# Frequency convolution in whole groups of eight chunks, in a two-layer sequence block

## The chip, the cores and the metric

The kernel runs on one core of a Trainium2 chip. The metric is the time of one execution on the device, in microseconds (us). TensorE (PE) does the matmuls, and its weight loads have a row of their own (PEld); VectorE (DVE), ScalarE (ACT), GpSimd (POOL) and SyncE (SP, which issues the transfers) work beside it, each through its own queue of instructions in program order. They wait for each other by semaphores.

## The reference

Two equal layers run one after the other on x of shape (4, 512, 128, 64): 4 sequences, 512 time steps, 128 frequencies and 64 channels. One layer, cut to what matters here:

```python
xn = layernorm(x)                        # over all 8192 of frequency x channel
k, v, r = xn @ Wk, xn @ Wv, sigmoid(xn @ Wr)
x = x + (r * scan(decay, k * v)) @ Wo    # "attention"
xn = layernorm(x)
fo = conv1d(xn, freq_W, 3 taps over frequency, 64 -> 64 channels)   # frequency convolution
x = x + gelu(fo + freq_b)
xn = layernorm(x)
to = layernorm(depthwise causal conv over time, 3 taps (xn))        # time convolution
x = x + to
x = x + (gelu(x @ ffn_W1 + ffn_b1) @ ffn_W2 + ffn_b2)               # 64 -> 256 -> 64
```

## The kernel before

A tile is 128 time steps of one sequence, so a layer has 16 tiles and both layers 32. On the chip a tile lies as 64 chunks (CH); a chunk is 128 partitions (two frequencies of 64 channels) by 128 time steps. `xt` holds the tile, and `to` the normalised copy with a zero chunk at either end, since the convolution reads the neighbours. A group (GC) is 8 chunks, so 1024 columns, and NG = 8 groups make a tile; half a group (HC) is 4 chunks or 512 columns, with NH = 16.

Each engine's queue is written out by hand, tile by tile. A tile has three stages: attention, second layernorm and frequency convolution; third layernorm and time convolution; and the feed-forward part. The change touches the first. In step s of it, for s from 0:

- TensorE computes the attention output of group s into `attn_ps` (four matmuls of 256 columns, L730), the convolution of two half groups j = 2s - 3 and 2s - 2 (L765 main, L766 and L768 edges), and then the Gram sums of two halves that are finished (L663, L664), from which the next layernorm takes its mean and variance. In step 1 and step 8 it also has some projections of the next tile (L678, L679).
- VectorE adds the attention output to x (L563), subtracts the mean and multiplies by the inverse deviation (L534, L541) into `z`, and adds finished gelus (`fo`) to x (L573).
- ScalarE applies gain and bias to the 8 chunks of z, into `to` (L298, "affine"), and then does two gelus of 512 columns from PSUM into `fo` (L330).

The main matmul takes a 128 x 128 block of weights that holds the taps within a chunk; two edge matmuls of 64 x 64 add the tap that reaches into the chunk before and the one behind, and run in opposite corners of the array, at the same time. Each matmul of the source shows in the trace as two passes (two instructions). `conv_ps` has two places of one PSUM bank each, `pf[:, 1]`, and so has `fo`, in `mid`. The convolution of half j waits until ScalarE has normalised the chunks up to the neighbour (`z_used`) and until the gelu of half j - 2 has emptied the bank (`fo_done`). When the last Gram sum is there (`gram_done`), VectorE begins the statistics of the time convolution stage (L422). The banks `py` hold the down projection of the feed-forward part and have nothing to do in this stage.

Of the kernel before, what the change touches and what calls it, by code (L numbers as in the profile page):

```python
# [20 lines left out]
ALU = mybir.AluOpType  # L21
ACT = mybir.ActivationFunctionType

P = 128
LAYERS = 2
BATCH, TIME, FREQ, HID = 4, 512, 128, 64
D = FREQ * HID
STATE = 64
CH = D // P
T = 128  # L30
# [3 lines left out]
GC = 8  # L34
NG = CH // GC
HC = GC // 2
# [18 lines left out]
def build(nc, x_in, out, weights):  # L55
# [3 lines left out]
    with ExitStack() as ctx:  # L59
# [42 lines left out]
        rr = wox[0:STATE, :]  # L102
        vlow = diag[0:STATE, 0:T]
        ulast = rows_b[:, 2 * T:3 * T].rearrange("p (c i) -> p c i", i=2)
        fo = mid[:, 0, :, :]
        vecp = z[:, 0, 0:HC + 1, :].rearrange("p a (b c) -> p (a b) c", c=CH)


# [1 line left out]
        pg = ps("pg", [P, 512])  # L110
        pf = ps("pf", [P, 2, 2, 512])
        py = ps("py", [P, 2, 512])
        attn_ps, conv_ps = pf[:, 0], pf[:, 1]
        tap_ps = pf.rearrange("p s a (c t) -> p s (a c) t", t=T)


# [169 lines left out]
        @block.scalar  # L286
        def _(act):
            def halves(s):

                return [(0, HC, 1), (HC, GC, 2)] if s == 0 else [(0, GC, s + 2)]  # L290

            def affine(dst, it, phase, s, scale, bias, also=None, part=None):

                for i0, i1, count in halves(s) if part is None else [(*part, s + 2)]:
                    act.wait_ge(z_ready, (it * 3 + phase) * ZS + count)
                    for i in range(i0, i1):
                        c = GC * s + i
                        last = nc.scalar.activation(dst(i), z[:, s % 2, i, :], ACT.Identity,  # L298
                                                    bias=bias[:, c:c + 1], scale=scale[:, c:c + 1])
                        if also is not None:  # L300
                            last = also(i)
                    if part is None or i1 == GC:
                        last.then_inc(z_used, 1)

            with act.Fori(0, LAYERS) as layer:

                act.wait_ge(w_loaded, (layer + 1) * (N_W_LOADS * 16))
                nc.scalar.activation(cols[0:STATE, 5:6], cols[0:STATE, 4:5], ACT.Exp).then_inc(prep_act, 1)
                act.wait_ge(prep_act, layer * 2 + 1)
                nc.scalar.activation(cols[0:STATE, 6:7], cols[0:STATE, 5:6], ACT.Exp, scale=-1.0).then_inc(prep_act, 1)  # L310

                def gate(ib):

                    act.wait_ge(gate_in, ib + 1)
                    nc.scalar.activation(rr, rr, ACT.Tanh, scale=0.5).then_inc(gate_done, 1)

                gate(layer * (TILES + 1))

                def tile(k, n, b):
                    it = layer * TILES + n  # L320

                    for s in range(NG + 2):
                        if s < NG:
                            affine(lambda i: to[:, 1 + GC * s + i, 1:T + 1], it, 0, s, vec[:, G2], vec[:, B2])
                        for j in (2 * s - 3, 2 * s - 2):
                            if 0 <= j < NH:
                                act.wait_ge(conv_done, it * NH + (j + 1))
                                if j >= 2:
                                    act.wait_ge(x2_done, it * NH + (j - 1))
                                nc.scalar.activation(fo[:, j % 2, :], conv_ps[:, j % 2, :], ACT.Gelu_apprx_tanh,  # L330
                                                     bias=cols[:, 0:1]).then_inc(fo_done, 1)

                    for s in range(NG):

                        if s >= 2:
                            act.wait_ge(to_done, it * NG + (s - 1))
                        affine(lambda i: to[:, 1 + GC * s + i, 1:T + 1], it, 1, s, tap[:, 2], tap[:, 3],
                               lambda i: nc.scalar.activation(tap_ps[:, s % 2, i, 1:T], z[:, s % 2, i, 0:T - 1],  # L338
                                                              ACT.Identity, scale=tap[:, 1, GC * s + i:GC * s + i + 1]))
                        nc.scalar.activation(ulast[:, GC * s:GC * (s + 1), :], z[:, s % 2, :, T - 2:T],  # L340
                                             ACT.Identity).then_inc(u_saved, 1)

                    for s in range(NG + 2):
                        if s < 2:
                            affine(lambda i: z[:, s % 2, i, :], it, 2, s, vec[:, G4], vec[:, B4])
                        if s >= 2:
                            for u in range(4 * (s - 2), 4 * (s - 1)):
                                act.wait_ge(up_done, it * NU + (u + 1))

                                if u >= 2:  # L350
                                    act.wait_ge(down_done, it * NU + (u - 1))
                                nc.scalar.activation(mid[:, u % 2], pf[:, u % 2], ACT.Gelu_apprx_tanh,  # L352
                                                     bias=cols[:, 1 + u % 2:2 + u % 2]).then_inc(mid_done, 1)
                                if u % 2 == 0 and s < NG:
                                    affine(lambda i: z[:, s % 2, i, :], it, 2, s, vec[:, G4], vec[:, B4],
                                           part=(u // 2 % 2 * HC, (u // 2 % 2 + 1) * HC))
                        if s == 4:
                            gate(layer * (TILES + 1) + n + 1)
                tile_loop(act, tile)


        @block.vector
        def _(dve):
# [5 lines left out]
            with dve.Fori(0, LAYERS) as layer:  # L369
# [145 lines left out]
                def tile(k, n, b):  # L515
# [41 lines left out]
                    for s in range(NG + 3):  # L557
                        if s < NG:
                            xg = x[:, GC * s:GC * (s + 1), 1:T + 1]
                            if GC * s % QC == 0:  # L560
                                dve.wait_ge(xt_loaded[GC * s // QC], (it + 1) * 16)
                            dve.wait_ge(attn_done, layer * (TILES * NG + 1) + n * NG + (s + 1))
                            v.tensor_tensor(xg, xg, attn_ps.rearrange("p a (c t) -> p (a c) t", t=T),  # L563
                                            ALU.add).then_inc(x1_done, 1)
                            dve.wait_ge(x1_done, it * NG + (s + 1))
                            if s >= 2:
                                dve.wait_ge(z_used, zs(0, s - 2))
                            normalise(x, GC * s, s, rows_b)
                        for j in (2 * (s - 1) - 3, 2 * (s - 1) - 2):
                            if 0 <= j < NH:  # L570
                                dve.wait_ge(fo_done, it * NH + (j + 1))
                                xh = x[:, HC * j:HC * (j + 1), 1:T + 1]
                                v.tensor_tensor(xh, xh, fo[:, j % 2].rearrange("p (c t) -> p c t", t=T),  # L573
                                                ALU.add).then_inc(x2_done, 1)


                    dve.wait_ge(gram_done, it * 2 + 1)
# [74 lines left out]
        def _(pe):  # L652
# [53 lines left out]
            with pe.Fori(0, LAYERS) as layer:  # L706
# [29 lines left out]
                def tile(k, n, b):  # L736
# [13 lines left out]
                    for s in range(NG + 4):  # L750
# [4 lines left out]
                            attn(s)  # L755
                        if s == 1:
                            project_next(C_A[1])
                        for j in (2 * s - 3, 2 * s - 2):
                            if 0 <= j < NH:

                                pe.wait_ge(z_used, it * (3 * ZS) + min(HC * (j + 1) // GC + 2, ZS))
                                if j >= 2:
                                    pe.wait_ge(fo_done, it * NH + (j - 1))
                                c = 1 + HC * j
                                mm(conv_ps[:, j % 2, :], w_main[:, :], to[:, c:c + HC, 1:T + 1], start=True, stop=False)  # L765
                                mm(conv_ps[0:HID, j % 2, :], w_edge[HID:P, :], to[HID:P, c - 1:c + HC - 1, 1:T + 1],  # L766
                                   start=False, stop=True)
                                mm(conv_ps[HID:P, j % 2, :], w_edge[0:HID, :], to[0:HID, c + 1:c + HC + 1, 1:T + 1],  # L768
                                   start=False, stop=True).then_inc(conv_done, 1)
                        for j in (2 * (s - 2) - 3, 2 * (s - 2) - 2):  # L770
                            if 0 <= j < NH:
                                pe.wait_ge(x2_done, it * NH + (j + 1))
                                for c in range(HC * j, HC * (j + 1)):
                                    last = gram(pg, 0, x, c, c == 0, c == CH - 1)
                    last.then_inc(gram_done, 1)


# [94 lines left out]
```

## Time and profile before

| | |
|---|---|
| median of 3 runs | 6771.7 us (6769.08 to 6774.57) |
| profiled execution | 6769.99 us, its span 6768.2 us |
| PE busy | 6049.3 us, 89% of the span |
| PEld busy | 3293.7 us, 49% |
| DVE busy | 4529.3 us, 67% |
| ACT busy | 4479.1 us, 66% |
| mean granted TensorE clock | 0.95 of 2.4 GHz |

The span reaches from the first to the last instruction of the program. Busy time is a sum over the whole span, and a busy matmul includes the time until its last column has come out, so matmuls overlap each other. A row's times count from the start of the span.

### The profile page before, as it was taken

To read this page: it belongs to the slowest core of one execution; us is meant where nothing else is said; L and a number is where in the kernel's file an instruction comes from. 1 tells how busy PE (TensorE), PEld (TensorE's weight loads), DVE (VectorE), ACT (ScalarE), POOL (GpSimd) and SP (SyncE) were. 2 spreads that over 40 slices of the span, in tenths; PEclk is the share of its full clock that TensorE was granted. 3 is DMA by queue.
4 is the path that set the end of the run, shared out by engine and by line. 5 is a ranking of instruction groups with operands and counts; after the bars stand their busy time and mean duration, and the time that the engine had idled before them with its cause. 6 is when DMAs were issued, how large, how long until landed. Compare 5 with 4: busy or idle time off the path is not lost. (4 is left out here: it accounts for less than half of the span.)

```text
span 6768.2 us, 128617 instructions
## 1 busy us (share of the span) xinstructions
PE 6049.3 (89%) x47852; PEld 3293.7 (49%) x47852; DVE 4529.3 (67%) x7863; ACT 4479.1 (66%) x10040; POOL 74.4 (1%) x151
## 2 busy tenths in 40 slices
PE   8888899888899988998888988898888998889998
PEld 5445544445444555444464555444454444454444
DVE  3777666676667676667647676667676666766676
ACT  2776666776667676667727676667766667766676
POOL 0000000000000000000000000000000000000000
PEclk9999999999999999999999999999999999999999
DMA  3221222211222212222232212222211222112221
GB/s 130 76 59 49 60 66 69 76 51 51 64 69 69 69 49 58 58 69 76 82 92 70 68 46 63 57 69 75 61 49 56 69 69 76 51 51 63 69 69 38
DMA packets 306983, 442.20 MB, mean 65 GB/s; under 512 B 8352, under 2 KB 271008, under 8 KB 271264
## 3 DMA queue, kind: packets, MB, share of 16 engines
q1 hardware_dynamic: 306336, 433.62, 22.1%
q8 instruction: 400, 6.55, 0.4%
q14 instruction: 247, 2.02, 0.1%
HBM read 299.38 MB, written 134.22 MB: 64 GB/s over the span
## 5 line engine op out<-in xcount | busy, mean ns | idle before, releaser
L352 ACT ACTIVATE mid<-pf,cols 128x1024 f32<-128x1024 f32 x1024 | 1130.0, 1107 | 446.4 <-PE pf L804 444.9
L298 ACT ACTIVATE to<-z,vec 128x128 f32<-128x128 f32 x2048 | 816.8, 482 | 826.4 <-DVE z L541 826.4
L298 ACT ACTIVATE to<-z,tap 128x128 f32<-128x128 f32 x2048 | 986.8, 482 | 278.6 <-DVE z L541 278.6
L804 PE MATMUL pf<-xt,w_up 64*128 64x512 f32 x4096 | 1168.0, 638 | 0.0
L820 PE MATMUL py<-mid,w_down 128*64 128x512 f32 x4096 | 1105.3, 618 | 44.7 <-ACT mid L352 44.7
L298 ACT ACTIVATE z<-z,vec 128x128 f32<-128x128 f32 x2048 | 836.1, 482 | 370.8 <-DVE z L541 366.4
L678 PE MATMUL pa<-xa,w_proj 128*128 128x128 f32 x4352 | 972.1, 308 | 12.8 <-issue 7.0
L679 PE MATMUL pa<-xa,w_proj 128*128 128x128 f32 x4352 | 916.5, 295 | 0.0
L663 PE MATMUL pg<-to 128*64 128x65 f32 x4096 | 375.1, 260 | 479.1 <-DVE to L599 478.0
L678 PEld LDWEIGHTS pa<-xa,w_proj 128*128 128x128 f32 x4352 | 742.3, 212 | 75.5 <-issue 37.7
L679 PEld LDWEIGHTS pa<-xa,w_proj 128*128 128x128 f32 x4352 | 735.7, 212 | 0.0
L338 ACT ACTIVATE pf<-z,tap 128x127 f32<-128x127 f32 x2048 | 716.6, 350 | 0.0
L765 PE MATMUL pf<-to,w_main 128*128 128x512 f32 x1024 | 576.5, 644 | 115.8 <-ACT mid L330 80.4
L804 PEld LDWEIGHTS pf<-xt,w_up 64*128 64x128 f32 x4096 | 327.3, 185 | 713.5 <-issue 657.1
L563 DVE TENSOR_TENSOR xt<-xt,pf 128x1024 f32<-128x1024 f32 x256 | 312.3, 1220 | 477.9 <-PE pf L730 475.4
L627 DVE TENSOR_TENSOR xt<-xt,z 128x1024 f32<-128x1024 f32 (+1 forms) x288 | 318.5, 1106 | 433.5 <-ACT z L298 428.7
L541 DVE TENSOR_TENSOR z<-z,rows 128x1024 f32<-128x1024 f32 (+1 forms) x512 | 592.8, 1158 | 16.4
L820 PEld LDWEIGHTS py<-mid,w_down 128*64 128x64 f32 x4096 | 202.6, 135 | 811.4 <-issue 471.3
L663 PEld LDWEIGHTS pg<-to 128*64 128x64 f32 x4096 | 334.6, 170 | 515.8 <-DVE to L599 364.7
L619 DVE SCALAR_TENSOR_TENSOR xt<-py,cols,xt 128x512 f32<-128x512 f32 x512 | 382.5, 747 | 283.3 <-PE py L820 280.2
L599 DVE SCALAR_TENSOR_TENSOR to<-z,tap,to 128x126 f32<-128x126 f32 x2048 | 555.7, 345 | 0.0
L768 PE MATMUL pf<-to,w_edge 64*64 64x512 f32 x1024 | 547.6, 615 | 0.0
(118 smaller groups left out, 8263.1 us busy)
## 6 DMA issues: line engine op xcount, KB each, us to landing
xa<-x_dram SPq DMA_DIRECT2D x68, 1024.0 KB, 6.3
xa<-x_mid_dram SPq DMA_DIRECT2D x68, 1024.0 KB, 6.2
xt<-x_dram SPq DMA_DIRECT2D x64, 1024.0 KB, 6.2
x_mid_dram<-xt SPq DMA_DIRECT2D x64, 1024.0 KB, 5.1
xt<-x_mid_dram SPq DMA_DIRECT2D x64, 1024.0 KB, 6.2
out_dram<-xt SPq DMA_DIRECT2D x64, 1024.0 KB, 5.1
w_proj<-w_proj_dram SPq DMA_DIRECT2D x8, 2072.0 KB, 14.3
w_out<-w_out_dram SPq DMA_DIRECT2D x2, 2048.0 KB, 11.7
```

The lines of the kernel that those rows point to most:

```text
L298: last = nc.scalar.activation(dst(i), z[:, s % 2, i, :], ACT.Identity, bias=bias[:, c:c + 1], scale=scale[:, c:c + 1])
L338: lambda i: nc.scalar.activation(tap_ps[:, s % 2, i, 1:T], z[:, s % 2, i, 0:T - 1], ACT.Identity, scale=tap[:, 1, GC * s + i:GC * s + i + 1]))
L352: nc.scalar.activation(mid[:, u % 2], pf[:, u % 2], ACT.Gelu_apprx_tanh, bias=cols[:, 1 + u % 2:2 + u % 2]).then_inc(mid_done, 1)
L541: v.tensor_tensor(z[:, s % 2, i0:i1], z[:, s % 2, i0:i1], rstd, ALU.mult).then_inc(z_ready, 1)
L599: last = v.scalar_tensor_tensor(out=tg[:, i, 2:T], in0=z[:, g % 2, i, 0:T - 2], scalar=tap[:, 0, c:c + 1], in1=tg[:, i, 2:T], op0=ALU.mult ...
L663: mm(bank[0:H, at:at + H + 1], x[:, c, 1:H + 1], x[:, c, 0:H + 1], start=first, stop=last, **more)
L678: mm(pa[:, 0:T], w_proj[:, c, 0:P], xc, start=c == 0, stop=c == CH - 1, skip_group_check=True)
L679: mm(pa[:, T:2 * T], w_proj[:, c, P:2 * P], xc, start=False, stop=c == CH - 1, skip_group_check=True)
L765: mm(conv_ps[:, j % 2, :], w_main[:, :], to[:, c:c + HC, 1:T + 1], start=True, stop=False)
L768: mm(conv_ps[HID:P, j % 2, :], w_edge[0:HID, :], to[0:HID, c + 1:c + HC + 1, 1:T + 1], start=False, stop=True).then_inc(conv_done, 1)
L804: last = mm(pf[:, u % 2, par, :], w_up[own, k * P:(k + 1) * P], xt[own, HC * j:HC * (j + 1), 1:T + 1], start=True, stop=True)
L820: last = mm(py[HID * par:HID * (par + 1), j % 2, :], w_down[:, k, :], mid[:, u % 2, par, :], start=k == 0, stop=k == 1)
```

## The change

The convolution goes by whole groups. TensorE does group g = s - 2 in step s: two main matmuls, then the edges of the first half, then those of the second. There are two places of two banks: even groups go to `pf[:, 1]`, odd ones to `py`. `fo` now takes all of `mid`, as two places of 1024 columns. ScalarE does one gelu of 1024 columns for a group (L330), VectorE one addition of 1024 columns (L573), for g = s - 3, and TensorE's Gram sums take group g = s - 4.

```diff
-        fo = mid[:, 0, :, :]
+        fo = mid.rearrange("p s k t -> p s (k t)")
...
-        attn_ps, conv_ps = pf[:, 0], pf[:, 1]
+        attn_ps, conv_ps = pf[:, 0], [pf[:, 1], py[:, :, :]]
...
-                        for j in (2 * s - 3, 2 * s - 2):
-                            if 0 <= j < NH:
-                                act.wait_ge(conv_done, it * NH + (j + 1))
-                                if j >= 2:
-                                    act.wait_ge(x2_done, it * NH + (j - 1))
-                                nc.scalar.activation(fo[:, j % 2, :], conv_ps[:, j % 2, :], ACT.Gelu_apprx_tanh,
-                                                     bias=cols[:, 0:1]).then_inc(fo_done, 1)
+                        g = s - 2
+                        if g >= 0:
+                            act.wait_ge(conv_done, it * NG + (g + 1))
+                            if g >= 2:
+                                act.wait_ge(x2_done, it * NG + (g - 1))
+                            nc.scalar.activation(fo[:, g % 2, :], conv_ps[g % 2].rearrange("p h t -> p (h t)"),
+                                                 ACT.Gelu_apprx_tanh, bias=cols[:, 0:1]).then_inc(fo_done, 1)
...
-                        for j in (2 * (s - 1) - 3, 2 * (s - 1) - 2):
-                            if 0 <= j < NH:
-                                dve.wait_ge(fo_done, it * NH + (j + 1))
-                                xh = x[:, HC * j:HC * (j + 1), 1:T + 1]
-                                v.tensor_tensor(xh, xh, fo[:, j % 2].rearrange("p (c t) -> p c t", t=T),
-                                                ALU.add).then_inc(x2_done, 1)
+                        g = s - 3
+                        if g >= 0:
+                            dve.wait_ge(fo_done, it * NG + (g + 1))
+                            xg = x[:, GC * g:GC * (g + 1), 1:T + 1]
+                            v.tensor_tensor(xg, xg, fo[:, g % 2].rearrange("p (c t) -> p c t", t=T),
+                                            ALU.add).then_inc(x2_done, 1)
...
-                        for j in (2 * s - 3, 2 * s - 2):
-                            if 0 <= j < NH:
-
-                                pe.wait_ge(z_used, it * (3 * ZS) + min(HC * (j + 1) // GC + 2, ZS))
-                                if j >= 2:
-                                    pe.wait_ge(fo_done, it * NH + (j - 1))
-                                c = 1 + HC * j
-                                mm(conv_ps[:, j % 2, :], w_main[:, :], to[:, c:c + HC, 1:T + 1], start=True, stop=False)
-                                mm(conv_ps[0:HID, j % 2, :], w_edge[HID:P, :], to[HID:P, c - 1:c + HC - 1, 1:T + 1],
+                        g = s - 2
+                        if 0 <= g < NG:
+                            pe.wait_ge(z_used, it * (3 * ZS) + min(g + 3, ZS))
+                            if g >= 2:
+                                pe.wait_ge(fo_done, it * NG + (g - 1))
+                            for h in range(2):
+                                c = 1 + GC * g + HC * h
+                                mm(conv_ps[g % 2][:, h, :], w_main[:, :], to[:, c:c + HC, 1:T + 1], start=True, stop=False)
+                            for h in range(2):
+                                c = 1 + GC * g + HC * h
+                                mm(conv_ps[g % 2][0:HID, h, :], w_edge[HID:P, :], to[HID:P, c - 1:c + HC - 1, 1:T + 1],
                                    start=False, stop=True)
-                                mm(conv_ps[HID:P, j % 2, :], w_edge[0:HID, :], to[0:HID, c + 1:c + HC + 1, 1:T + 1],
-                                   start=False, stop=True).then_inc(conv_done, 1)
-                        for j in (2 * (s - 2) - 3, 2 * (s - 2) - 2):
-                            if 0 <= j < NH:
-                                pe.wait_ge(x2_done, it * NH + (j + 1))
-                                for c in range(HC * j, HC * (j + 1)):
-                                    last = gram(pg, 0, x, c, c == 0, c == CH - 1)
+                                last = mm(conv_ps[g % 2][HID:P, h, :], w_edge[0:HID, :],
+                                          to[0:HID, c + 1:c + HC + 1, 1:T + 1], start=False, stop=True)
+                            last.then_inc(conv_done, 1)
+                        g = s - 4
+                        if g >= 0:
+                            pe.wait_ge(x2_done, it * NG + (g + 1))
+                            for c in range(GC * g, GC * (g + 1)):
+                                last = gram(pg, 0, x, c, c == 0, c == CH - 1)
```

TensorE's queue at the start of a tile, before the change, from the end of step 1 on, behind the projections (L678, L679) and their Gram sums. A half convolution stands ahead of the attention of step 2, and the next two halves behind it. The semaphore that an instruction waits for stands in brackets, and register and ISA rows only prepare such waits:

```order
L761 ISA
L765 MATMUL pf<-to,w_main 128x512 [waits z_used]
L766 MATMUL pf<-to,w_edge 64x512
L768 MATMUL pf<-to,w_edge 64x512
L754 REGISTER_ALU
L730 MATMUL pf<-sr,w_out 128x256 [waits x1_done]
L730 MATMUL pf<-sr,w_out 128x256 x3
L761 REGISTER_ALU
L765 MATMUL pf<-to,w_main 128x512 [waits z_used]
L766 MATMUL pf<-to,w_edge 64x512
L768 MATMUL pf<-to,w_edge 64x512
```

The same place with the change, again directly behind the projections and their Gram sums (here L768 and L770 are the edges):

```order
L754 REGISTER_ALU
L730 MATMUL pf<-sr,w_out 128x256 [waits x1_done]
L730 MATMUL pf<-sr,w_out 128x256 x3
L760 ISA
L765 MATMUL pf<-to,w_main 128x512 [waits z_used]
L765 MATMUL pf<-to,w_main 128x512
L768 MATMUL pf<-to,w_edge 64x512
L770 MATMUL pf<-to,w_edge 64x512
L768 MATMUL pf<-to,w_edge 64x512
L770 MATMUL pf<-to,w_edge 64x512
```

The half convolution ahead of the attention is gone from there, so the attention follows the projections at once; the first whole group stands behind it, and within it the mains and the edges stand together.

ScalarE's queue at the same time, before the change, from the affine of step 2 on:

```order
L298 ACTIVATE to<-z,vec 128x128 [waits z_ready]
L298 ACTIVATE to<-z,vec 128x128 x7
L327 REGISTER_ALU
L330 ACTIVATE mid<-pf,cols 128x512 [waits conv_done]
L327 REGISTER_ALU
L330 ACTIVATE mid<-pf,cols 128x512 [waits x2_done,conv_done]
```

And with the change:

```order
L298 ACTIVATE to<-z,vec 128x128 [waits z_ready]
L298 ACTIVATE to<-z,vec 128x128 x7
L327 REGISTER_ALU
L330 ACTIVATE mid<-py,cols 128x1024 [waits conv_done]
```

Two gelus behind an affine became one of twice the width. The second piece is from step 3, the first step in which the odd place, `py`, is read.

## Rows read from the trace of the kernel before

**Rows 1.** Busy time by engine in the first stage of one tile (window, length).

```profile
core 0: us, PE busy (x) PEld busy (x) DVE busy (x) ACT busy (x) POOL busy (x), PEclk, DMA share, GB/s
2979.54:3044.00 64.46, 60.81 (x477) 30.95 (x476) 39.49 (x44) 35.01 (x80) 0.00 (x0) 1.00 0.12 34
```

**Rows 2.** Timeline of VectorE in that stage: start us, us.

```profile
2979.54 1.21 DVE L563 TENSOR_TENSOR xt<-xt,pf 128x1024 f32<-128x1024 f32 x1
...
2996.62 1.22 DVE L563 TENSOR_TENSOR xt<-xt,pf 128x1024 f32<-128x1024 f32 x1 [2.58 <-PE pf L730]
...
3011.53 1.22 DVE L563 TENSOR_TENSOR xt<-xt,pf 128x1024 f32<-128x1024 f32 x1 [2.45 <-PE pf L730]
...
3044.00 0.23 DVE L422 SCALAR_TENSOR_TENSOR pg<-pg,ident_half 128x64 f32<-128x64 f32 x1 [1.07 <-PE pg L664]
```

**Rows 3.** Timeline of ScalarE in that stage.

```profile
2987.22 3.19 ACT L298 ACTIVATE to<-z,vec 128x128 f32<-128x128 f32 x8 [1.79 <-DVE z L541]
...
3000.48 3.19 ACT L298 ACTIVATE to<-z,vec 128x128 f32<-128x128 f32 x8 [2.68 <-DVE z L541]
3003.58 1.24 ACT L330 ACTIVATE mid<-pf,cols 128x512 f32<-128x512 f32 x2
```

**Rows 4.** Groups by line, both kinds of gelu: busy us, mean ns of one.

```profile
L352 ACT ACTIVATE mid<-pf,cols 128x1024 f32<-128x1024 f32 x1024 | 1130.0, 1107 | 446.4 <-PE pf L804 444.9
...
L330 ACT ACTIVATE mid<-pf,cols 128x512 f32<-128x512 f32 x512 | 325.3, 672 | 175.9 <-PE pf L768 175.8
```

**Rows 5.** Timeline of TensorE, one step in mid-stage.

```profile
3008.42 0.27 PE L663 MATMUL pg<-xt 128*64 128x65 f32 x1
...
3009.50 2.00 PE L730 MATMUL pf<-sr,w_out 128*128 128x256 f32 x8
...
3011.73 1.13 PE L765 MATMUL pf<-to,w_main 128*128 128x512 f32 x2 [0.23 <-ACT mid L330]
3012.79 0.64 PE L766 MATMUL pf<-to,w_edge 64*64 64x512 f32 x1
...
3013.79 1.13 PE L765 MATMUL pf<-to,w_main 128*128 128x512 f32 x2
```

**Rows 6.** Timeline of TensorE in short windows: one attention pass, then two.

```profile
2980.81 0.48 PE L730 MATMUL pf<-sr,w_out 128*128 128x256 f32 x1
...
2980.81 0.70 PE L730 MATMUL pf<-sr,w_out 128*128 128x256 f32 x2
```

**Rows 7.** Timeline of TensorE, the first two mains of the tile.

```profile
2985.48 1.12 PE L765 MATMUL pf<-to,w_main 128*128 128x512 f32 x2 [0.28 <-ACT to L298]
...
2990.46 1.13 PE L765 MATMUL pf<-to,w_main 128*128 128x512 f32 x2 [0.92 <-ACT to L298]
```

**Rows 8.** Timeline of TensorE, mains behind the last affine, the last one below.

```profile
3034.13 1.13 PE L765 MATMUL pf<-to,w_main 128*128 128x512 f32 x2 [0.73 <-ACT mid L330]
...
3039.34 1.13 PE L765 MATMUL pf<-to,w_main 128*128 128x512 f32 x2
```

**Rows 9.** Timeline of TensorE in three tiles, the first Gram matmul behind a wait.

```profile
1005.78 0.36 PE L663 MATMUL pg<-to 128*64 128x65 f32 x1 [4.59 <-DVE to L599]
...
1426.83 0.37 PE L663 MATMUL pg<-to 128*64 128x65 f32 x1 [3.37 <-DVE to L599]
...
3057.72 0.27 PE L663 MATMUL pg<-to 128*64 128x65 f32 x1 [4.59 <-DVE to L599]
```

**Rows 10.** Stretches, TensorE only: length, busy (count), granted clock.

```profile
1003.17:1010.00 6.83, 4.22 (x46) 0.50 0.00 1
1426.42:1429.83 3.41, 3.00 (x37) 0.50 0.01 2
1033.40:1040.00 6.60, 4.35 (x74) 1.00 0.15 42
2061.30:2064.71 3.41, 3.17 (x38) 0.50 0.00 0
3058.00:3061.41 3.41, 3.41 (x38) 0.50 0.03 7
```

## The prediction

> **What bounds the kernel now.** The page's shares of busy time (the small table above) make TensorE look like the limit and VectorE and ScalarE two thirds busy. They are averages over three stages of a tile, so I went on to the busy time of the stage that the diff touches, in the tile whose first attention addition starts at 2979.54. There TensorE is busy 60.81 of 64.46 us, VectorE 39.49, ScalarE 35.01, and the granted clock is 1.00, the 2.4 GHz level [rows 1]. A reader could stop at TensorE. The timelines show more: the additions L563 on VectorE come 14.91 us apart for two steps (2996.62 to 3011.53) [rows 2], and this time is a ring through three engines:
>
> - VectorE: from an addition to the first affine of its group on ScalarE, 2996.62 to 3000.48, 3.86 us [rows 2, 3].
> - ScalarE: from there to the gelus at 3003.58, 3.10 [rows 3]; the first half gelu, 0.67 [rows 4], and 0.05 until TensorE starts: 0.72.
> - TensorE: two half convolutions of 2.06 each (3011.73 to 3013.79), 4.12; the Gram matmuls, 1.08 (3008.42 to 3009.50); the attention matmuls until the next addition, 2.03 (3009.50 to 3011.53) [rows 2, 5].
>
> 3.86 + 3.10 + 0.72 + 4.12 + 1.08 + 2.03 = 14.91. What ties it together is that a convolution waits for a gelu which stands behind an affine in ScalarE's queue: the wait is put down to L330 [rows 5]. The stage ends with the statistics at 3044.00, 64.46 us after it began [rows 2].
>
> **The change at a steady clock.** Three things move.
>
> (1) The wait. With two places of a whole group each, a convolution needs the gelu of two steps ago, long done. It still needs the affine of the next group, and starts 3.19 + 0.05 us after that affine started (this wait has a row: affine at 2987.22, convolution at 2990.46 [rows 3, 7]) instead of 3.10 + 0.72: 0.58 less.
>
> (2) The order main, main, edges, edges. Today each change of shape has a gap: an edge starts 1.06 after its main, the next main 1.00 after the edges [rows 5]. Matmuls of one shape behind each other have none: a pass of 256 columns adds 0.22 (0.48 for one, 0.70 for two) [rows 6], so a pass of 512 adds 0.43, a second main of two passes 0.86, a second pair of edges 0.86. A group takes 1.06 + 0.86 + 1.00 + 0.86 = 3.78 instead of 4.12: 0.34 less. Bounds: 3.44 (eight passes, no gap anywhere) and 4.12 (no gain). I take 3.78, since the two changes of shape that stay are measured and the rest is like the attention row.
>
> (3) The wide gelu (1.11 [rows 4] for two of 0.67) and the wide addition (1.22, as L563 of that width [rows 2]). In mid-stage they lie beside the ring and free engines that wait anyway: worth nothing. At the end they have no cover: the last group passes convolution, gelu, addition and Gram undivided.
>
> The sum for one tile:
>
> - The first convolution starts at 2990.46 as before, behind the same affine, and saves 0.34.
> - Two double steps save 2 x (0.58 + 0.34) = 1.84.
> - The convolution behind the last affine starts 0.58 earlier.
> - The tail. Before: from that convolution at 3034.13 to the statistics at 3044.00, 9.87 us, the last piece in it half a group (from 3039.34, 4.66) [rows 2, 8]. After: convolution 3.78, Gram 1.08, last convolution 3.85 (3.78 and some 0.07 until its last column is out), handoff 0.05, gelu 1.11, 0.03, addition 1.23, 0.05, Gram 1.15 (likewise), 0.06, together 12.39; the handoffs are of the size of the 0.05 above. The half step that is lost costs 2.52.
>
> -0.34 - 1.84 - 0.58 + 2.52 = -0.24 us a tile, and there are 32 tiles (16 in each layer): -8 us. Five convolutions are on this path, so each 0.1 us on a group is 0.5 a tile. At a steady clock the edits nearly cancel: a quicker ring pays for a longer tail.
>
> **The hole, and the clock.** The change also moves work away from one place. Early in a tile TensorE was free at 2985.20 and had the first half convolution from 2985.48, then attention, and idled only 0.92 before the next convolution at 2990.46 [rows 7]. Now that half is gone. Attention follows the projections at about 2985.1 and ends at 2987.1, and the first whole group still waits for the affine until 2990.46. This is a hole of 3.4 us. As a wait it costs nothing, but the work behind it, convolution and attention, is on the path.
>
> What such holes do is in this trace. The time convolution stage has one of 4.59 that ends at 3057.72; from 3058.00 to 3061.41 the granted clock is 0.50, the 1.2 GHz level. In another tile this hole ends at 1005.78, and 1003.17 to 1010.00 is at 0.50. One of 3.37 ends at 1426.83, and 1426.42 to 1429.83 is at 0.50. Shorter ones go either way: 1033.40 to 1040.00, with 2.25 us idle, stays at 1.00, while 2061.30 to 2064.71, behind an equal wait, is at 0.50 [rows 9, 10]. A Gram matmul that starts in such a stretch takes 0.36 or 0.37, one that starts at full clock 0.27 [rows 9]. The new hole is as long as the 3.37 one and stands in all 32 tiles, so I expect the clock to fall in nearly every tile, onto the convolution behind the hole.
>
> The price is half of TensorE's busy time in the low stretch: 3.00 busy gives 1.5, 3.41 gives 1.7, 4.22 gives 2.1 [rows 10]. Lower bound 1.5; upper bound 3.4, a stretch of 6.83 that lies wholly in busy time. I take 2.1: short and long ones both occur, and a long one lies partly in the hole. Nothing makes it good later, since the late addition on VectorE starts the ring. In the stage shown there is no low stretch before [rows 1].
>
> **Sum.** -0.24 + 2.1 = +1.86 us a tile, times 32 is +59.5. The profiled execution took 6769.99 with its span of 6768.2, and becomes 6829.5. The median of the runs shown, 6771.7, is 1.7 above it; so the prediction is 6831. The prices 1.5 and 3.4 give 6812 and 6873, the likeliest case's own range.
>
> **Rivals.**
>
> A. The clock holds. For it: it is one hole in otherwise dense work, and 2.25 once left the clock up. Against it: 3.37 and 4.59 did not. Time: 6771.7 - 8 = 6764. Within 0.2%, 13.5 us, a measurement of this kernel can hardly be told from no change; this case is no change, and becomes faster from a group of 3.74 down (0.2 more a tile, 6758). It has decided if the first main of a tile and its twin run at full speed.
>
> B. The new order saves nothing and a group takes 4.12. For it: two mains load weights into the same rows of the array, and so do the edges. Against it: so do the attention passes, and they come 0.22 apart [rows 6]. It adds 5 x 0.34 = 1.70 a tile: 6818 with a steady clock, 6886 with the falls. The Trainium skill, in "TensorE: Matmul & The Clock Gate", Part 3 on packing small matmuls, has the rule that a weight load overlaps running matmuls only when its row group differs. By that rule B would come true; the attention rows contradict it, and the measurement decides.
>
> C. A second low stretch in a tile. Before the third convolution the wait grows: 3.86 + 3.24 = 7.10 from an addition to the convolution, against 3.78 + 2.03 = 5.81 of TensorE's own work, 1.3 us or a little more idle. If that too brings the clock down, another 1.7 a tile: 6885. Against it: it is shorter than all the holes above.
>
> **Chances.** Forecast 0.62, A 0.20 (0.08 of it faster), B 0.10, C 0.08. So slower by over 0.2% 0.80, within it 0.12, faster 0.08. The range of 6760 to 6880 holds the forecast, most of A and the lower part of B and C.
>
> **What would show it.** Right: about 3.4 us idle before the first L765 of a tile; a granted clock under 1.00 in the first stage; L563 14.0 us apart for two steps in mid-stage; a group of 3.78 at full clock; a longer way from the last edge matmul to the statistics; a stage of 66.3 us on average. Wrong: a clock of 1.00 there (A), edges that start 2.1 after the first main at full clock (B), or a ring that stays at 14.9, which would mean that it wasn't the gelu that held it.

## The result and the profile after

The changed kernel takes 6820.24 us (median of 4 runs, 6819.02 to 6823.48), the kernel before 6773.14 beside it (6769.08 to 6775.08). The ratio is 1.0071, with a 95% interval of 1.0054 to 1.0089: slower by 0.7%. The prediction was 6831, slower by over 0.2% with a chance of 0.80.

The page of the changed kernel. TensorE is busy for less time than before (6049.3 us), and the span is 51 us longer:

```profile
span 6819.3 us, 126537 instructions
...
PE 5998.8 (88%) x47852; PEld 3362.3 (49%) x47852; DVE 4507.1 (66%) x7607; ACT 4440.8 (65%) x9784; POOL 74.4 (1%) x151
```

Less busy time, a longer span, and a mean granted clock of 0.939 instead of 0.950: the profile has to be read tile by tile. Busy time by engine in the first stage of three tiles of the changed kernel, from the first L563 to L422 as in [rows 1]; columns as there, the granted clock after POOL:

```profile
310.74:377.78 67.04, 60.05 (x477) 33.19 (x476) 38.84 (x36) 33.84 (x72) 0.00 (x0) 0.95 0.11 33
1968.77:2034.58 65.81, 58.83 (x477) 32.90 (x476) 38.84 (x35) 33.84 (x72) 0.00 (x0) 0.97 0.12 33
2174.70:2238.95 64.25, 57.27 (x477) 32.41 (x476) 38.84 (x36) 33.85 (x72) 0.00 (x0) 1.00 0.12 34
```

The same 477 matmuls take three different times. In the first two rows the granted clock is below 1.00; a fall, in what follows, is a drop of the clock to 1.2 GHz, and a low stretch is the time that it stays there. All 32 tiles fall into these three kinds: 7 take 64.24 to 64.26, 12 take 65.79 to 65.95, 13 take 66.92 to 67.11. Before, 30 of the 32 take 64.45 to 64.48.

The stretches around the first convolution, TensorE alone (length, busy with its count, granted clock, DMA share, GB/s):

```profile
320.60:327.43 6.83, 5.77 (x10) 0.50 0.13 38
1979.47:1982.89 3.42, 3.20 (x4) 0.50 0.03 10
2182.29:2185.63 3.34, 0.01 (x1) 1.00 0.88 270
2185.63:2193.00 7.37, 7.37 (x24) 1.00 0.00 0
```

The third row is the hole: 3.34 us with nothing to do, in a tile that kept its clock. The first two are stretches at 1.2 GHz in the other kinds of tile. TensorE's timeline at the start and at the end of the stage (start us, us, what it waited for in brackets):

```profile
321.66 3.78 PE L765 MATMUL pf<-to,w_main 128*128 128x512 f32 x4 [3.34 <-ACT to L298]
325.37 1.11 PE L768 MATMUL pf<-to,w_edge 64*64 64x512 f32 x1
...
2180.29 1.99 PE L730 MATMUL pf<-sr,w_out 128*128 128x256 f32 x8
2185.62 1.99 PE L765 MATMUL pf<-to,w_main 128*128 128x512 f32 x4 [3.34 <-ACT to L298]
2187.54 0.64 PE L768 MATMUL pf<-to,w_edge 64*64 64x512 f32 x1
...
2189.41 1.99 PE L730 MATMUL pf<-sr,w_out 128*128 128x256 f32 x8
...
2198.55 1.99 PE L765 MATMUL pf<-to,w_main 128*128 128x512 f32 x4 [1.64 <-ACT to L298]
...
2226.55 1.99 PE L765 MATMUL pf<-to,w_main 128*128 128x512 f32 x4 [1.00 <-ACT to L298]
```

Set against [rows 7], the wait of 0.92 before the first convolution behind attention became 3.34. At 2.4 GHz the two mains take 1.92 (2185.62 to 2187.54) and the whole group 3.79 (to 2189.41). In the other tile, behind an equal wait, the mains alone take 3.71 (321.66 to 325.37).

VectorE's timeline in the tile that kept its clock, which answers to [rows 2]:

```profile
2174.70 1.21 DVE L563 TENSOR_TENSOR xt<-xt,pf 128x1024 f32<-128x1024 f32 x1
...
2191.44 1.22 DVE L563 TENSOR_TENSOR xt<-xt,pf 128x1024 f32<-128x1024 f32 x1 [5.25 <-PE pf L730]
...
2205.44 1.22 DVE L563 TENSOR_TENSOR xt<-xt,pf 128x1024 f32<-128x1024 f32 x1 [3.53 <-PE pf L730]
...
2219.45 1.22 DVE L563 TENSOR_TENSOR xt<-xt,pf 128x1024 f32<-128x1024 f32 x1 [2.44 <-PE pf L730]
...
2236.47 1.23 DVE L573 TENSOR_TENSOR xt<-xt,mid 128x1024 f32<-128x1024 f32 x1 [3.64 <-ACT mid L330]
...
2238.95 0.23 DVE L422 SCALAR_TENSOR_TENSOR pg<-pg,ident_half 128x64 f32<-128x64 f32 x1 [1.25 <-PE pg L664]
```

And the groups of gelus by line, the wide one in place of the narrow one of [rows 4] (busy us, mean ns of one):

```profile
L330 ACT ACTIVATE mid<-pf,cols 128x1024 f32<-128x1024 f32 x128 | 141.2, 1103 | 145.6 <-PE pf L770 145.0
L330 ACT ACTIVATE mid<-py,cols 128x1024 f32<-128x1024 f32 x128 | 140.6, 1098 | 120.1 <-PE py L770 120.1
```

The wide gelu takes the 1.1 that was put into the tail. Two steps take 14.00 (2191.44 to 2205.44) where they took 14.91. The additions of the steps between, which are not shown, lie less evenly (two of them are 15.09 apart), but the convolutions that wait for an affine agree: from 2198.55 to 2226.55, four steps, it is 28.00. The tail, from the convolution behind the last affine to the statistics, takes 12.40 (2226.55 to 2238.95) where it took 9.87.

So the time went here. The 32 first stages together grew by 47.0 us, from 2064.3 to 2111.3, of the 51.1 that the span grew. Of these 47.0, the falls are 12 x 1.63 + 13 x 2.75 = +55.3; the shorter steady stage is -0.21 x 32 = -6.7; and two low stretches of before are gone, one in each of two tiles (stages of 65.24 and 65.23, so 0.78 each), -1.6. The other 4 us lie outside the first stage, most of them in the tiles at a change of sequence, and were not followed.

When the clock falls goes with how long it stays low. In the 13 tiles of the dearest kind it falls 0.9 to 1.3 us before the hole ends, and the low stretch is 6.83 us long; in the 12 others it falls in the last 0.3 us of the hole or up to 0.1 behind it, and the stretch is 3.41.

### The profile page after: what moved, and what is told of

It is laid out like the page before. It is cut to its first block and busy times, and to the rows that moved or that the text cites. A ratio compares the mean times of both kernels' runs of the same rounds, so it can differ in the third digit from the quotient of the medians.

```text
span 6819.3 us, 126537 instructions
## 1 busy us (share of the span) xinstructions
PE 5998.8 (88%) x47852; PEld 3362.3 (49%) x47852; DVE 4507.1 (66%) x7607; ACT 4440.8 (65%) x9784; POOL 74.4 (1%) x151
## 5 line engine op out<-in xcount | busy, mean ns | idle before, releaser
L678 PE MATMUL pa<-xa,w_proj 128*128 128x128 f32 x4352 | 975.6, 309 | 13.3 <-issue 7.5
L679 PE MATMUL pa<-xa,w_proj 128*128 128x128 f32 x4352 | 921.3, 297 | 0.0
L678 PEld LDWEIGHTS pa<-xa,w_proj 128*128 128x128 f32 x4352 | 746.1, 213 | 75.9 <-issue 38.2
L679 PEld LDWEIGHTS pa<-xa,w_proj 128*128 128x128 f32 x4352 | 741.1, 213 | 0.0
L563 DVE TENSOR_TENSOR xt<-xt,pf 128x1024 f32<-128x1024 f32 x256 | 312.2, 1219 | 490.8 <-PE pf L730 488.2
L730 PE MATMUL pf<-sr,w_out 128*128 128x256 f32 x2064 | 516.5, 393 | 10.6 <-DVE xt L563 10.6
L573 DVE TENSOR_TENSOR xt<-xt,mid 128x1024 f32<-128x1024 f32 x256 | 312.6, 1221 | 307.3 <-ACT mid L330 307.3
```

The costliest lines, as they stand in the source:

```text
L678: mm(pa[:, 0:T], w_proj[:, c, 0:P], xc, start=c == 0, stop=c == CH - 1, skip_group_check=True)
L679: mm(pa[:, T:2 * T], w_proj[:, c, P:2 * P], xc, start=False, stop=c == CH - 1, skip_group_check=True)
L730: last = mm(attn_ps[:, i // 2, (i % 2) * 2 * T:(i % 2 + 1) * 2 * T], w_out[:, GC * s // 2 + i, :], sr[:, :], start=True, stop=True)
```

## The experiments

The theory: the ring and the order of the convolution give what was forecast, the longer tail takes most of it back, and the whole loss is the clock that falls behind the hole. The rivals: B of the prediction (the order main, main, edges, edges is worth nothing), which would leave some of the loss at a steady clock; and a loss in the tail or the shared banks, which a full clock wouldn't give back. A second question came up on the way: which version keeps the gain without the price? The kernel before took 6772.1 to 6772.3 beside these runs.

### Filling the hole with idle matmuls

```diff
                         if s == 1:
                             project_next(C_A[1])
+                        if s == 2:
+                            for i in range(14):
+                                mm(py[:, 1, 0:T], ident[:, :], ones[:, :], start=True, stop=True)
```

The 14 matmuls are added work whose result nobody reads.

> The changed kernel, with 14 matmuls of 128x128x128 between the second attention and the first whole group of a tile; nobody reads their result. They fill the hole of 3.4 us and take about 3.1. If the fall of the clock behind the hole is the whole loss, no tile falls: the first stage is 64.25 us in all 32 tiles, as in the 7 tiles of the changed kernel that kept the clock, and the time is 6773 - 0.21 x 32 = 6766. If the loss comes from something else in the change (the banks of py as second place, the wide gelu and addition), the added work changes nothing and it stays at 6820.

Measured: 6768.29, ratio 0.9994 (0.9985 to 1.0003), 52 us less than the changed kernel. Stage and fill in this kernel, by windows and by TensorE's timeline:

```profile
2159.62:2223.87 64.25, 60.39 (x505) 35.70 (x504) 38.84 (x35) 33.84 (x72) 0.00 (x0) 1.00 0.12 34
```

```profile
2167.05 3.29 PE L760 MATMUL py<-ones,ident 128*128 128x128 f32 x28
2170.55 1.99 PE L768 MATMUL pf<-to,w_main 128*128 128x512 f32 x4 [0.22 <-ACT to L298]
```

The convolution starts no earlier, since it still waits for the same affine (0.22 us). Only TensorE is no longer idle, and 31 of the 32 tiles take 64.24 to 64.26. Work that does nothing brings 52 us: the loss is the clock behind the hole, all of it. At a steady clock the change is worth nothing that can be measured, as the terms of the prediction said.

### The same with the order of before

```diff
                             for h in range(2):
                                 c = 1 + GC * g + HC * h
                                 mm(conv_ps[g % 2][:, h, :], w_main[:, :], to[:, c:c + HC, 1:T + 1], start=True, stop=False)
-                            for h in range(2):
-                                c = 1 + GC * g + HC * h
                                 mm(conv_ps[g % 2][0:HID, h, :], w_edge[HID:P, :], to[HID:P, c - 1:c + HC - 1, 1:T + 1],
```

> The same filled kernel, but within a group main and edges of the first half, then main and edges of the second, as before the change. If a change of shape costs what the rows say, a group takes 4.12 instead of 3.78, five groups lie on the path, and each tile takes 1.70 more than in the filled kernel: 6766 + 54 = 6820. If matmuls gain nothing from standing beside their kind, or the gain lies off the path, 6766.

Measured: 6823.16, 1.0075 (1.0061 to 1.0089). Its stage, and its mains and edges in TensorE's timeline:

```profile
2174.39:2240.36 65.97, 63.13 (x505) 34.37 (x504) 38.84 (x36) 33.85 (x72) 0.00 (x0) 1.00 0.11 33
```

```profile
2198.58 1.13 PE L768 MATMUL pf<-to,w_main 128*128 128x512 f32 x2 [1.30 <-ACT to L298]
2199.63 0.64 PE L769 MATMUL pf<-to,w_edge 64*64 64x512 f32 x1
...
2200.64 0.70 PE L768 MATMUL pf<-to,w_main 128*128 128x512 f32 x1
```

And weight loads (PEld) of the changed kernel, in the group of mains and edges that starts at 2185.62:

```profile
2186.16 0.19 PEld L765 LDWEIGHTS pf<-to,w_main 128*128 128x128 f32 x1 [0.24 <-issue]
...
2187.54 0.13 PEld L768 LDWEIGHTS pf<-to,w_edge 64*64 64x64 f32 x1 [0.76 <-issue]
```

A main to its edge is 1.05, from there to the next main 1.01, as in [rows 5], and the stage is 1.72 longer at the same full clock, where 5 x 0.34 = 1.70 was reckoned. Rival B is refuted. So is the rule of the Trainium skill that stood behind it ("TensorE: Matmul & The Clock Gate", Part 3, a weight load overlaps only with another row group): by it two mains would come one behind the other with the load between them, and the order would be worth nothing. But the two take 1.92 together, and a load for the second main starts at 2186.16, while mains run. The load for the first edge starts only with its matmul, at 2187.54. The Trainium skill's page "TensorEngine Tiling (Array Packing)", Key Properties, says that a change of tiling mode drains the engine. These rows agree that a change has a price, and give its size: the order saves two changes of shape in a group, 0.34, so 0.17 for one. Whether it is the drain or the late weight load that takes this time, they don't tell.

### Four places of half a group

Here the kernel before is the start, not the changed one. Convolution, gelu, addition and Gram stay in halves, in the old order; only the places are four, the two banks of `pf[:, 1]` and the two of `py`.

```diff
-        attn_ps, conv_ps = pf[:, 0], pf[:, 1]
+        attn_ps, conv_ps = pf[:, 0], [pf[:, 1, 0], pf[:, 1, 1], py[:, 0], py[:, 1]]
...
-                                if j >= 2:
-                                    pe.wait_ge(fo_done, it * NH + (j - 1))
+                                if j >= 4:
+                                    pe.wait_ge(fo_done, it * NH + (j - 3))
```

> The kernel before, with half groups as they were, but four places for them: pf[:, 1] and py, one bank each, and four pieces of mid for the gelus. Only the wait for a gelu behind an affine goes. If that wait held the ring, it shrinks by 0.58 per double step, three times in a tile: 64.46 - 1.74 = 62.72 for the stage, and 6773 - 56 = 6717. No hole arises, so the clock stays. If the ring is held by something else, 6773.

Measured: 6720.84, 0.9924 (0.991 to 0.9937). The stage:

```profile
2143.31:2206.27 62.96, 60.24 (x477) 30.97 (x476) 39.49 (x43) 35.02 (x80) 0.00 (x0) 1.00 0.12 34
```

1.50 less than before, where 1.74 was expected: the ring without the wait for a gelu, two steps in 14.42 us (2160.39 to 2174.81 by L563) instead of 14.91, and a tail that stays in halves. The wait is worth 0.49 here and not 0.58; the rest was not followed. The first half convolution stands where it stood, so there is no hole.

### Four places, and the mains and edges paired

```diff
-                        for j in (2 * s - 3, 2 * s - 2):
...
+                        pair = [j for j in (2 * s - 3, 2 * s - 2) if 0 <= j < NH]
+                        for j in pair:
...
+                            mm(conv_ps[j % 4], w_main[:, :], to[:, c:c + HC, 1:T + 1], start=True, stop=False)
+                        for j in pair:
+                            c, bank = 1 + HC * j, conv_ps[j % 4]
```

> Four places of half a group, and the two halves of a step in the order main, main, edges, edges; the half steps at both ends of a tile stay. Wait and order together, without the hole and without the longer tail: 1.74 from the wait and 4 x 0.34 from the pairs on the path, 3.1 a tile, 6773 - 99 = 6674, with a stage of 61.4. If TensorE's wider waits bring the clock down here too, about 1.5 to 2.1 of it are lost per tile: 6720 to 6740.

Measured: 6678.84, 0.9861 (0.9846 to 0.9877). The stage, and the end of it on TensorE:

```profile
2130.53:2192.13 61.60, 58.38 (x477) 32.09 (x476) 39.51 (x44) 35.02 (x80) 0.00 (x0) 1.00 0.12 35
```

```profile
2182.60 1.12 PE L764 MATMUL pf<-to,w_main 128*128 128x512 f32 x2 [0.80 <-ACT to L298]
2183.56 1.02 PE L764 MATMUL py<-to,w_main 128*128 128x512 f32 x2
```

This is the fastest version, 1.4% below the kernel before and 141 us below the changed one, of which 52 are the falls: the changed kernel with its hole filled is 89 us slower. The order gives another 1.36 a tile. From 2182.60 to the statistics at 2192.12 the tail takes 9.52, against 12.40 with whole groups, and 2.88 in 32 tiles is 92. So what the change gained lay in the number of places and in the order, and the width of the pieces only cost.

### Real work in the hole

Five chunks of the next tile's projections move from the end of the stage (`E_A`) into the hole.

```diff
-            C_A, D_WAIT_A, D_A, E_WAIT_A, E_A = (3, 4, 2), 3, (10, 2, 2, 2, 4, 4, 5, 5), 5, 13
+            C_A, D_WAIT_A, D_A, E_WAIT_A, E_A = (3, 4, 2, 5), 3, (10, 2, 2, 2, 4, 4, 5, 5), 5, 8
...
+                        if s == 2:
+                            project_next(C_A[3])
```

> The changed kernel with five projection chunks of the next tile in the hole, between the second attention and the first whole group; they are taken from the 13 that follow the second row broadcast before the feed-forward part. If the hole's cost is the clock alone, real work holds it up as well as idle matmuls do: 64.25 us for the first stage and 6768. If those projections stood on the path before the feed-forward part (0.56 us a chunk), another 2.8 us a tile go: 6678; the traces show ScalarE going from its affines straight into the first gelu there, so I expect 6768.

Measured: 6802.41, 1.0045 (1.0031 to 1.0059): the expectation missed by 34 us. The first stage did what it should, 64.25 in most tiles. The place that the work came from did not. Waits of TensorE in this kernel (us in total, times, longest):

```profile
PE pf L767 <- ACT to L298: 111.4, 121, 1.6
PE py L825 <- ACT mid L352: 109.0, 35, 3.4
```

The second of these waits in the changed kernel:

```profile
PE py L823 <- ACT mid L352: 44.8, 64, 1.0
```

One row of TensorE's timeline in the kernel with the moved chunks, and the stretch behind it:

```profile
2098.16 1.12 PE L825 MATMUL py<-mid,w_down 128*64 128x512 f32 x2 [3.37 <-ACT mid L352]
```

```profile
2097.60:2104.43 6.83, 6.27 (x14) 0.50 0.01 4
```

The hole moved. Before the feed-forward part TensorE now waits 3.37 us for a gelu, where the changed kernel waits 1.0 at most, and the clock falls there instead, in 29 of the 32 tiles. Besides, five tiles at the start of a sequence began in a low stretch (stages of 65.48 to 65.50); in the kernel before it was two.

### Real work in one hole, idle matmuls in the other

```diff
                     project_next(E_A)
+                    for i in range(13):
+                        mm(py[:, 1, 0:T], ident[:, :], ones[:, :], start=True, stop=True)
```

This stands on top of the kernel above; again nobody reads the result.

> The kernel with five projection chunks in the early hole, and 13 idle matmuls where these chunks came from, behind the last projections before the feed-forward part. There the trace of the moved chunks shows a wait of 3.37 us instead of 1.00, and low stretches behind it. If that second hole is what made moving real work cost 34 us against idle matmuls, filling it brings the time back to about 6768 (up to 6775, since a few tiles also begin in a low stretch). If the moved chunks cost time in another way, it stays near 6802.

Measured: 6757.4, 0.9978 (0.9969 to 0.9987). The wait before the feed-forward part, in the same view:

```profile
PE py L827 <- ACT mid L352: 35.8, 64, 0.7
```

The wait is 0.7 at most and the clock holds there: the second fall had cost 45 us (6802.4 to 6757.4). So this version is 11 us below the first experiment, which was not expected. From the statistics to the next tile it is 139.78 us (tile that starts at 2155.25), against 140.12 in the changed kernel (2174.70). The traces show where. VectorE's wait for the second row broadcast (L688), in the first experiment and then here:

```profile
2284.49 0.69 DVE L534 TENSOR_TENSOR z<-to,pg 128x512 f32<-128x512 f32 x1 [1.87 <-PE pg L688]
```

```profile
2279.76 0.69 DVE L534 TENSOR_TENSOR z<-to,pg 128x512 f32<-128x512 f32 x1 [1.53 <-PE pg L688]
```

The wait is 0.34 shorter, and in 32 tiles that is 11 us. Ahead of this broadcast stand five chunks of projections. In the first experiment they come as two and three, with Gram sums between; since five chunks went earlier, they come in one piece here. That this is what makes the broadcast earlier was not tested.

### Half the fill

As the first experiment, with 7 idle matmuls instead of 14.

> The filled kernel with 7 of the 14 idle matmuls: a hole of 3.4 us becomes one of about 1.8. If the fall of the clock depends on how long TensorE idles there, few or no tiles fall: 6768, at most 6785. If any wait behind the attention brings it down, it stays near 6820.

Measured: 6766.66, 0.9992 (0.9983 to 1.0001). The hole in TensorE's timeline:

```profile
2165.75 1.72 PE L760 MATMUL py<-ones,ident 128*128 128x128 f32 x14
2169.25 1.99 PE L768 MATMUL pf<-to,w_main 128*128 128x512 f32 x4 [1.77 <-ACT to L298]
```

Behind the hole of 1.77, which stands in 28 tiles, the clock fell in none. Half the fill does as much as the whole. That does not make 1.8 us a safe length everywhere: in this same run the clock fell behind waits of 1.87 and 1.80 for the attention at the start of two tiles (stages of 64.70 and 64.79).

### The tail in halves again, with the hole filled

The last group alone passes gelu, addition and Gram in halves, on top of the first experiment.

```diff
-                            nc.scalar.activation(fo[:, g % 2, :], conv_ps[g % 2].rearrange("p h t -> p (h t)"),
...
+                            for h in ((0, 1), (1, 2)) if g == NG - 1 else ((0, 2),):
...
-                            last.then_inc(conv_done, 1)
+                                if h == 1 or g == NG - 1:
+                                    last.then_inc(conv_done, 1)
```

> The kernel filled with idle matmuls, whose last group of a tile passes gelu, addition and Gram in two halves, each half signalled behind its own edges; the order main, main, edges, edges stays. If the lost half step at the end is what eats the ring's gain, the end is again bound by TensorE's 20 Gram chunks behind the last convolution (2.60 us as before the change) instead of 3.74: 1.15 less a tile, 6768 - 37 = 6731. If the end is hidden by other work, 6768.

Measured: 6749.41, 0.9967 (0.9955 to 0.9979). It is better than the whole tail, 19 us below the first experiment, where 37 were expected. The stage is 63.79, so 0.46 less and not 1.15; that is 15 of the 19 us, and the rest was not followed. TensorE and VectorE at its end:

```profile
3027.74 1.99 PE L772 MATMUL py<-to,w_main 128*128 128x512 f32 x4
...
3031.53 0.27 PE L667 MATMUL pg<-xt 128*64 128x65 f32 x1
```

```profile
3034.59 0.23 DVE L425 SCALAR_TENSOR_TENSOR pg<-pg,ident_half 128x64 f32<-128x64 f32 x1 [1.54 <-PE pg L668]
```

From 3031.53 on TensorE does Gram sums without a wait, 3.06 us until the statistics. What I had left out is that 24 chunks stand behind the last convolution: a whole group in one piece makes the sums of the groups before it late too. What there was to gain is TensorE's wait for the last wide addition, in the changed kernel 14.7 us in 32 tiles, 0.46 each:

```profile
PE pg L663 <- DVE xt L573: 14.7, 32, 0.5
```

That wait is gone, and TensorE itself is what ends last.

### A hole put into the fastest version

The paired four-places version, with its first half convolution moved behind the attention of step 2, as the change does it.

```diff
-                        pair = [j for j in (2 * s - 3, 2 * s - 2) if 0 <= j < NH]
+                        pair = {1: [], 2: [0, 1, 2]}.get(s, [j for j in (2 * s - 3, 2 * s - 2) if 0 <= j < NH])
```

> The fastest kernel so far, four places of half a group in pairs, with one move: the first half convolution of a tile goes behind the attention of step 2 and is done together with the next two. This opens the same hole of 3.4 us. Three mains and three pairs of edges instead of two lie on the path: 4 passes of 0.43, 1.72 a tile, 6679 + 55 = 6734 if the clock stays. With the falls as in the changed kernel, 1.8 a tile on average, 6792. A hole without the whole groups then costs as much as with them.

Measured: 6734.03, 0.9944 (0.9931 to 0.9958). That is the time given for a clock that holds, and it is so by accident. Windows of two tiles, then TensorE's timeline in them:

```profile
3870.61:3933.07 62.46, 57.50 (x477) 32.24 (x476) 39.57 (x44) 35.01 (x80) 0.00 (x0) 1.00 0.12 35
4073.19:4137.28 64.09, 59.13 (x477) 32.60 (x476) 39.56 (x43) 35.02 (x80) 0.00 (x0) 0.97 0.12 34
```

```profile
3878.03 1.02 PE L764 MATMUL pf<-to,w_main 128*128 128x512 f32 x2
3881.53 1.13 PE L764 MATMUL pf<-to,w_main 128*128 128x512 f32 x2 [2.47 <-ACT to L298]
...
4080.61 1.02 PE L764 MATMUL pf<-to,w_main 128*128 128x512 f32 x2
4084.11 1.58 PE L764 MATMUL pf<-to,w_main 128*128 128x512 f32 x2 [2.48 <-ACT to L298]
4085.48 1.91 PE L764 MATMUL py<-to,w_main 128*128 128x512 f32 x2
```

The first main needs only affines that are done, and runs ahead of the hole, so the hole is 2.48 and not 3.4, and only its edges come onto the path. A tile that keeps its clock takes 62.46, 0.86 above the paired version, and one that falls 64.09, 1.63 more. With 19 falls that makes 0.86 x 32 + 1.63 x 19 = +58.5 in the first stages, which measure +58.6. The clock fell behind 19 of the 27 holes of 2.48, though they are shorter than the change's own.

## Why the prediction was right

- **The ring, and the wait for the gelu.** Forecast 14.91 less 0.92, so 13.99 for two steps; measured 14.00 to 14.01. With the places alone doubled and the order kept, it is 14.42: the wait, 0.49 of the 0.58. The step is right, though with small pieces it is worth a little less.
- **The order.** Forecast 3.78 a group, measured 3.79, and undoing it costs 1.72 a tile where 5 x 0.34 = 1.70 was said. The attention passes of [rows 6] were the right rows to take it from.
- **The tail.** Forecast 12.39, measured 12.40. The sum at a steady clock: forecast -0.24 a tile, measured 64.25 against 64.46, so -0.21.
- **The hole.** Forecast 3.4, measured 3.33 or 3.34 in 30 tiles; in the first tile of either layer 2.89 and 2.88, and there the clock held.
- **The falls: the one term that was mis-sized.** The prediction took 2.1 for a fall and let it fall in all 32 tiles. A fall costs 1.63 (a low stretch of 3.4 us) or 2.75 (6.8), 2.21 on average, so the price was about right, if a little low. But 25 tiles fell and not 32: 55 us instead of 67. These 12 us are about the difference between 6831 and the 6820 measured; the smaller terms go both ways (4 us outside the stage are added, two low stretches of before are gone). "In nearly every tile" was read from three holes, of 3.37 and 4.59, that all fell [rows 9, 10]. More rows would not have corrected it: in the trace of before, all 32 holes of 4.59 in the time convolution stage and all 8 of 3.37 have a fall in them or within 1 us behind. Nor is it the length alone that let 5 holes of 3.34 pass: in the kernel with the moved chunks, 3 of the 32 holes of 3.37 before the feed-forward part passed too.
- **The rivals.** A (the clock holds) came true in 7 tiles of 32, and the idle matmuls show what it would have been as a whole: 6768, where 6764 was worked out. B is refuted. C, a second low stretch behind the third convolution's wait, which did grow to 1.64, appears in no tile.

What decides between a tile that falls and one that doesn't, behind equal holes of 3.34, no experiment here tested; it stays open.

## What to carry to other kernels

Before work is moved away from a place, look at what TensorE does there afterwards: a wait that is free by the path can still cost, since the work behind it may run at half the clock, and the next tile's work or a few idle matmuls in the hole take that price away, if they don't open a hole elsewhere. To take a wait out of a ring, add places and keep the pieces small: four places of half a group keep what two of a whole group give back in their tail, 6679 against 6768 with the hole filled. And matmuls of one shape belong together, where the order is free.

## What was not expected of the hardware

- The same hole in the same kernel goes three ways: no fall, 3.4 us or 6.8 us at 1.2 GHz. Counted over the runs, for the hole behind the attention of step 2: with 1.77 us idle none of 28 tiles fell, with 2.48 19 of 27, with 3.34 25 of 30. In other places shorter waits were enough: in the kernel before, two of the six tiles that begin with a wait of 1.5 to 2.2 for the attention fell behind it (1.81 and 2.22, with stages of 65.24 and 65.23).
- What a low stretch costs depends on where it lies. Behind the hole of the first stage, a stretch of 3.42 with 3.20 busy cost 1.6, half its busy time. Before the feed-forward part of the kernel with the moved chunks, a stretch of 3.41, all of it busy, cost about 1.1 (205.13 from tile to tile with it, 204.02 where that hole is filled), and one of 6.83 with 6.27 busy about 2.4 (206.47), less than half the busy time in both cases.
- A change between a matmul of 128 x 128 and one of 64 x 64 costs about 0.17 us here, and ten of them on the path of a tile were worth 55 us of the whole program (6823 against 6768).
